# Cross-attention kernel: x's subtractions one slot later on VectorE, two groups of TensorE transposes moved across the table product

**Trace summary.** The page is one execution under the profiler, slowest core; times in us unless marked ns, Lnnn a source line. Parts: engine busy times, 40 slices in busy tenths (PEclk is TensorE's granted clock), DMA queues, the critical chain, the costliest instruction groups (busy, mean ns, idle before and its releaser), DMA issues.

```text
span 318.9 us, 8813 instructions
## 1 busy us (share of the span) xinstructions
PE 302.9 (95%) x2289; PEld 288.6 (91%) x2289; DVE 268.1 (84%) x1861; ACT 276.3 (87%) x1168; POOL 210.4 (66%) x372
## 2 busy tenths in 40 slices
PE   4899899999999999999999999999999999998976
PEld 3798769888999999999999999999999999998964
DVE  5766847898889888988898889897998899888985
ACT  3736589999999999999999999989999999999942
POOL 3043328688878687878968786778787878676200
PEclk9999999999999999999999999999999999999999
DMA  6980003000120212011201111011202120010011
GB/s 206 346 238 0 1 13 85 2 2 2 32 64 25 62 32 64 24 63 32 63 25 39 47 30 53 15 62 36 62 24 63 34 62 24 23 33 22 23 43 64
DMA packets 15130, 17.02 MB, mean 53 GB/s; under 512 B 2592, under 2 KB 14536, under 8 KB 15080
## 3 DMA queue, kind: packets, MB, share of 16 engines
q1 hardware_dynamic: 15080, 16.44, 16.8%
HBM read 10.55 MB, written 5.24 MB: 50 GB/s over the span
## 4 chain that ended last, share of the span: by engine, by line
PE 70%; DVE 14%; ACT 11%; issue 1%; DMA 1%; POOL 1%; SPq 1%; POOLq 0%
PE gv_ps L1072 19%; PE mi_ps L1107 12%; PE mi_ps L1031 11%; PE et_ps L1059 9%; PE sc_ps L1051 8%; ACT e_sb L619 7%; DVE place_ctxT L795 4%; DVE xl L759 2%; DVE negmax L787 2%; PE mi_ps L1085 2%; PE gv_ps L1186 2%; PE mi_ps L1009 2%; DMA place_ctx<-in_ctx 1%; DVE ktok L847 1%; PE sc_ps L1166 1%
## 5 line engine op out<-in xcount | busy, mean ns | idle before, releaser
L619 ACT ACTIVATE e_sb<-sc_ps,negmax 128x60 f32<-128x60 f32 x640 | 152.0, 349 | 4.9 <-DVE negmax L787 2.9
L795 DVE CUSTOM_DVE_ANT_0 place_ctxT<-gv_ps,e_sb 128x60 f32<-128x60 f32 x640 | 101.0, 213 | 21.9 <-PE gv_ps L1072 19.7
L1072 PE MATMUL gv_ps<-tab,place_w 128*128 128x160 f32 x640 | 113.2, 299 | 0.0
L1072 PEld LDWEIGHTS gv_ps<-tab,place_w 128*128 128x128 f32 x640 | 93.7, 189 | 0.3 <-ACT place_w L637 0.2
L1051 PE MATMUL sc_ps<-km,qs 128*128 128x256 f32 x320 | 77.0, 322 | 0.1
L637 ACT COPY place_w<-et_ps 128x256 f32<-128x256 f32 x160 | 67.0, 419 | 0.2
L1059 PE MATMUL et_ps<-ident,e_sb 128*128 128x128 f32 x320 | 62.6, 277 | 4.4 <-ACT e_sb L619 1.9
L787 DVE TENSOR_REDUCE negmax<-sc_ps 128x4 f32<-128x240 f32 x160 | 63.5, 397 | 0.0
L795 DVE DVE_READ_ACCUMULATOR2_ANT quad<- 128x1 f32 x640 | 52.6, 82 | 0.0
L1059 PEld LDWEIGHTS et_ps<-ident,e_sb 128*128 128x128 f32 x320 | 41.5, 141 | 11.0 <-ACT e_sb L619 9.8
L420 POOL TENSOR_TENSOR km<-ktok,group_mask 128x512 fp32r<-128x512 f32 x40 | 41.3, 1040 | 14.3 <-DVE ktok L847 7.8
(11 more groups left out here) (184 smaller groups left out, 550.6 us busy)
## 6 DMA issues: line engine op xcount, KB each, us to landing
x_nat<-in_x SPq DMA_DIRECT2D x16, 320.0 KB, 3.1
out<-place_w SPq DMA_DIRECT2D x32, 160.0 KB, 1.8
place_ctx<-in_ctx SPq DMA_DIRECT2D x4, 256.0 KB, 3.1
place_w<-in_L_xattn_W_v SPq DMA_DIRECT2D x1, 640.0 KB, 6.3
place_w<-in_L_xattn_W_k SPq DMA_DIRECT2D x1, 640.0 KB, 7.6
place_w<-in_L_xattn_W_k_ip SPq DMA_DIRECT2D x1, 640.0 KB, 9.0
place_w<-in_L_xattn_W_v_ip SPq DMA_DIRECT2D x1, 640.0 KB, 9.1
place_ctxT<-in_L_xattn_W_out SPq DMA_DIRECT2D x1, 640.0 KB
```

The source lines that it names most:

```text
L619: last = nc.scalar.activation(e_sb[:, slot, TOK * j:TOK * j + T], sc_ps[:, bank, TOK * j:TOK * j + T], ACT.Exp, bias=negmax[:, slot, j:j + 1])
L795: last = v.tensor_tensor_reduce(out=junk[:, u % 2, j, 0:T], in0=gv_ps[:, u % 2, TABW * j:TABW * j + T], in1=e_sb[:, u % ERING, TOK * j:TOK ...
L1072: last = mm(gv_ps[:, u % 2, 2 * TABW * r:2 * TABW * r + 2 * TABW], eT[:, u % TRING, P * r:P * r + P], tab[:, b % 2, h:h + 2, :].rearrange( ...
```

**Timings so far.**

| what | before |
|---|---|
| time, median of 3 | 322.41 us |
| profiled execution | 320.57 us, span 318.9 us |
| busy in the whole span | TensorE 95%, ScalarE 87%, VectorE 84%, GpSimd 66% |
| busy in 154 to 170 us, of 16 us | TensorE 15.87, ScalarE 15.29, VectorE 14.42, GpSimd 12.62 |
| granted TensorE clock | 1.00 |
| four multiply-and-sums of a unit (VectorE) | begin at 158.55 us; the next operation at 159.12 us |

**Task.**

```python
q = heads(x @ W_q); k_t = heads(text @ W_k); v_t = heads(text @ W_v)
probs_t = softmax(einsum('bhsd,bhtd->bhst', q, k_t) * attn_scale)
text_out = einsum('bhst,bhtd->bhsd', probs_t, v_t)
attn_scores = einsum('bhsd,bhnd->bhsn', q, heads(ip @ W_k_ip)) * attn_scale
qsem = l2norm(einsum('bhst,bte->bhse', probs_t, text))
sem = einsum('bhse,bne->bhsn', qsem, l2norm(ip))
probs_ip = softmax(attn_scores + 0.5 * sem) * spatial_mask
out = (text_out + probs_ip @ heads(ip @ W_v_ip)) @ W_out + b_out + x
```

**Change tried.** On VectorE the subtraction of x's chunks 0 and 1 (`m == 0`) leaves the end of slot 8 and stands in slot 9 behind that slot's maxima; the subtraction of chunk 2 (`m == 1`) stays in slot 9, but moves from ahead of the four multiply-and-sums to behind them. On TensorE the table product of slot 8 had stood ahead of the third chunk's transposes and now stands behind them; the table product of slot 9 had stood behind the attn transposes and now stands ahead of them. No instruction is added or removed.

```diff
                 if u + LEAD < ALL_UNITS:
                     maxima(u + LEAD)
+                kind, m, index = misc_task(u - 2)
+                if kind == "x" and m == 0:
+                    x_low(index, m)
...
                 kind, m, index = misc_task(u - 1)
-                if kind == "x" and m == 1:
-                    x_low(index, m)
                 if 0 <= u - 1 < ALL_UNITS:
                     quadratic(u - 1)
                 if top is not None:
                     dve.wait_ge(fused_made, top + 1)
                     v.tensor_reduce(ipmax[:, ring(top)], fused[:, ring(top)], AX_X, ALU.max).then_inc(ipmax_made, 1)
-                if kind == "x" and m == 0:
+                if kind == "x" and m == 1:
                     x_low(index, m)
...
                 kind, n, index = misc_task(u)
-                early = (kind, n) == ("x", 1) or u >= ALL_UNITS - 4
+                early = (kind == "at" and u % HALF_UNITS == HALF_UNITS - 1) or u >= ALL_UNITS - 4
                 if early and u < ALL_UNITS:
                     table_products(u)
                 if (kind, n) == ("x", 1):
                     x_transposes(index, 1)
```

**Effect.** Faster: a run takes 1.1% less time than it did.

The changed kernel takes 318.9 us (median of four runs, 318.37 to 319.01) against 322.55 us (321.0 to 322.83) for the kernel before, measured beside it: a ratio of 0.9891, 95% interval 0.9864 to 0.9918. It is faster by 3.65 us, between 2.6 and 4.4 us by the interval. Run a second time beside three variants it took 318.97 us against 322.94 us, ratio 0.9875 (0.984 to 0.9911).

A forecast was written before the change was run, and what follows sets the result against it. TensorE was taken to set the pace, losing only one 0.37 us wait per half; with 0.12 to 0.2 us coming back, net about 0.22 us in each of 14 halves, 3.1 us, gave 319.3 us, range 317.0 to 322.0.

The forecast's parts named there:

- TensorE sets the pace, so what it stops waiting for comes off the time: Steady stretch: TensorE 15.87 us busy in 16, fullest engine; it can lose one wait per half, 0.37 us each.
- Two things hold the exponentials, the maxima and the third chunk's copy: ScalarE's exponentials: maxima stood behind VectorE's first subtraction, third chunk's copy waited 0.31 us; moving both starts them near 158.65 us.
- The attn transposes reach their bank about when the first subtraction has released it: TensorE's attn transposes, now behind the table product, want their bank about when VectorE's first subtraction ends, near 158.2 us.
- The whole old wait is worth 0.37 us a half: TensorE's wait for one unit's exponentials: at most 14 x 0.37 = 5.2 us to win, no work removed.
- A new wait of 0.12 to 0.2 us at the q projection comes back: Second subtraction ends near 159.3 us, q projection wants it near 159.15; some 0.12 to 0.2 us of wait returns.
- The number of halves: Net gain of about 0.22 us counted in each of 14 halves: 3.1 us.
- The strongest way to the slow side: Late subtractions hold attn transposes and q projection 0.6 us a half, delaying next maxima: 325.6 us; slower given 0.10.

**Why the prediction was right.**

The forecast was 319.3 us, from a net gain of 0.22 us in each of 14 halves; the kernel took 318.9 us, down from 322.55 us. The main cause is the one it named: in the steady part TensorE was full but for one wait of 0.37 us a half, at the transposes of the exponentials, and the change takes that wait away. Before, TensorE waited 4.5 us for these exponentials in 12 times between 90 and 290 us; after, no wait of TensorE is listed there, it is busy 16.00 us of 16, and a half takes 16.49 us in place of 16.76 us. The size a half was near partly by luck: the forecast had the wait at 0.37 us and 0.15 us coming back, the runs show 0.35 us and 0.08 us.

- **TensorE sets the pace, so what it stops waiting for comes off the time.** Right. The period fell by 0.27 us; eleven such periods, from 87.61 to 271.97 us before and from 89.24 to 270.66 us after, make 2.94 us, the remaining parts of the run 0.49 us, in sum 3.43 us by the profiles and 3.65 us by the medians. The Trainium skill says the same as a general aim (Perfetto Trace Analysis, Optimization Strategies): when the matrix engine idles for other engines, it is those that block it that should be improved. This trace agrees, and shows that order alone can do it: with the same work on VectorE and ScalarE in another order TensorE no longer waits, and the time fell.
- **Two things hold the exponentials, the maxima and the third chunk's copy.** Right, and both had to go. With VectorE's new order alone the kernel took 322.01 us, ratio 0.9993 (0.9957 to 1.0028); with TensorE's new order alone 321.99 us, ratio 0.9988 (0.9959 to 1.0017). With all but the earlier transposes of the third chunk the period was 16.71 us, since the copy then held the exponentials.
- **The attn transposes reach their bank about when the first subtraction has released it, because they now stand behind the table product.** Right; this third move is the condition for the other two. With all of the change but it, the period was 16.76 us again, with TensorE held about 0.33 us a half in front of these transposes. With it they began 0.25 us after the subtraction's end.
- **The whole old wait is worth 0.37 us a half.** Nearly: the profile lists 0.37 us, but from the attn transposes to the next scores TensorE took 1.43 us with the wait and 1.08 us in the other slot with the same work and no wait, so removing it could win 0.35 us.
- **A new wait of 0.12 to 0.2 us at the q projection comes back.** It came back smaller, and the step has two errors that cancel in part. The forecast had the second subtraction end near 159.3 us; on the same scale it ended at 159.07 us. And it set this end against the time at which the q projection wants to begin without the hand-over between them, which is 0.12 us. What the hold cost is 0.08 to 0.09 us: the projection begins 0.32 us behind the scores ahead of it (159.44 to 159.76) in place of 0.23 us. With 0.35 us won this gives the 0.27 us of the period. The transposes of the exponentials also begin only 0.05 us after the exponentials end, but this costs nothing: with ScalarE's copy of the third chunk moved behind the exponentials, these ended 0.24 us ahead of their transposes, and from the attn transposes to the next scores TensorE took the same 0.57 us.
- **The number of halves.** The forecast counted 14 halves at 0.22 us. The full gain came in about 12 (eleven periods and the end), at 0.27 us each, and the first three gave 0.01, 0.14 and 0.05 us. With 14 halves in place of 12 and 0.22 us in place of 0.27 us the two errors nearly cancel (3.1 us forecast, 3.43 us by the profiles), which is luck.
- **The strongest way to the slow side** was that the late subtractions hold TensorE for 0.6 us a half. It did not come, but it was close: without the move of the attn transposes, the first subtraction's hold alone ate the whole gain.

What the forecast did not ask is which parts are idle. The move of the second subtraction is: with it back in its old place the kernel took 318.91 us beside 318.97 us. It trades one hold for another: ahead of the multiply-and-sums it frees the q projection (0.08 us), but the exponentials after them come later and hold their transposes (0.06 us). The gain is that of the other three moves together.

**What to carry to other kernels.**

When one engine is full but for a single wait, look for everything that the waited-for work needs, and for who will be early once it moves: here three moves won at most 0.05 us of the 0.27 us a half in every combination tried that left one out, and 3.65 us in all together. Before moving work on a full engine, ask what wait it covers where it stands: putting the q projection behind the table product cost 5.9 us against the changed kernel (324.76 to 318.9 us), mostly because the projection had covered GpSimd's table in every second half: with the projection back in front in those halves, and only there, the kernel took 319.55 us. Read small gains by the distance between repeated events in the trace, which was steady to 0.01 us here while whole runs of one kernel scattered by more than 1 us; compare whole runs at the same granted clock. And price a hold by the distance between the operations on both sides of it, not by the wait that is listed or by its mere presence: of two holds in the changed kernel one cost 0.08 us a half and the other nothing.

**What the runs showed of the hardware.**

- The distance from a producer's end to the consumer's first instruction was steady, and differs by the operations: 0.05 or 0.06 us from ScalarE's exponentials to TensorE's weight load, 0.12 us from VectorE's subtraction to TensorE's weight load, both in waits that the profile lists and in holds that it does not. From ScalarE's copy of results to the table product it was 0.12 us in the one place seen, so it does not go by the pair of engines alone. A gap of just this size points to a hold, and the gap does not say what the hold costs. A TensorE that is busy 16.00 of 16 us still had a hold that cost time: with the q projection's hold gone (the second subtraction ahead again, and ScalarE's copy of attn ahead of its copy of results) a half took 16.41 or 16.42 us in place of 16.49 us.
- The granted clock is part of the scatter of whole runs. The changed kernel was profiled once with it at 1.00 throughout and once with it at 0.51 between 309.0 and 312.5 us, with TensorE busy 6.71 and 6.72 us in the 9 us ahead of that. From the last x transposes to the end the first took 46.6 us (270.66 to 317.3) and the second 47.6 us (270.06 to 317.7). In the runs taken together with it, those of the kernel before at a mean clock of 1.00 had a median of 321.96 us (five runs) and the changed kernel's 318.29 and 318.33 us: 3.65 us apart, so the clock does not make the gain.
- The start of a run varies by itself: the transposes of x for the second half began at 39.07 to 41.19 us in all of these profiles but one, with the same prologue in the code; it was 43.42 us in the profile of the kernel without the attn transposes' move, where the granted clock was 0.51 between 37.8 and 44.7 us. The load of x is not all of it: the first four transposes of x took 0.65 us before (at 8.74 us) and 1.11 us after (at 10.29 us), though the profile has the clock at 1.00 in both places. The profiled executions before and after hid more than half of the gain by it.
